# Graph attention with a residual norm: branch tests of the first two blocks made apart, other shares of work, a new order on every engine

## What was changed

Tests of the first two blocks were made 512 columns wide for both blocks at once, in 16 steps of four chunks; now each block has its own 16 steps, 256 columns wide. The last two blocks keep their 16 steps of 512. So there are 48 steps, 17 of them on VectorE (6 of 32 before). ScalarE makes the weight products of 11 of 16 groups of nodes (5 before). h goes through four PSUM banks up to group 9 (5 before). Two waits are added. TensorE, ScalarE, VectorE and the loads get a new order; the order lists are cut here.

```diff
--- before.py
+++ after.py
@@ -32,6 +32,7 @@
 
 HALF = 4
 NH = NC // HALF
+STEPS = 3 * NH
 
 NADJ = 3
 NV = 4
@@ -45,12 +46,12 @@
 COL_S, COL_D, COL_Z, COL_BIG, COL_NEG = range(NW)
 
 
-H_ON_ACT = (1, 2, 3, 4, 5, 6, 7, 8, 9, 10, 11, 12, 13, 14, 15)
-PRODUCTS_ON_ACT = (2, 5, 7, 9, 12)
-
-H_FOUR = 6
-
-DVE_HALVES = (3, 4, 6, 8, 10, 13)
+H_ON_ACT = (0, 1, 3, 4, 5, 6, 7, 8, 9, 10, 11, 12, 13, 14, 15)
+PRODUCTS_ON_ACT = (3, 4, 5, 7, 8, 9, 10, 11, 12, 13, 15)
+
+H_FOUR = 10
+
+DVE_TESTS = (2, 4, 6, 8, 10, 16, 17, 19, 21, 25, 34, 35, 36, 38, 39, 40, 47)
 
 THR = 1e-4
 SLOPE = 0.2
@@ -279,13 +280,20 @@
         def by_chunk(buffer, k):
             return buffer.rearrange("p (c m) -> p c m", m=BLOCKS[block(k)[0]])
 
-        def halves_before(half, on_dve):
-            return sum((h in DVE_HALVES) == on_dve for h in range(half))
-
-        def half_of(k):
+        def tests_before(step, on_dve):
+            return sum((h in DVE_TESTS) == on_dve for h in range(step))
+
+        def tests_of(k):
 
             n, _ = block(k)
-            return FIRST[n] // PAIR * NH + -(-(chunks_of(k)[-1] + 1) // HALF)
+            return min(n, 2) * NH + -(-(chunks_of(k)[-1] + 1) // HALF)
+
+        def test_places(step):
+
+            if step < 2 * NH:
+                n = step // NH
+                return 0, step % NH * HALF, slice(FIRST[n], FIRST[n] + BLOCKS[n])
+            return 1, step % NH * HALF, slice(0, PAIR)
 
         def products_before(p):
             return sum(q not in PRODUCTS_ON_ACT for q in range(p))
@@ -328,11 +336,13 @@
             sp.dma_start(W_sb[:], W).then_inc(w_loaded, 16)
             for q in range(1, 8):
                 load_x(q)
+            for k in range(0, 9):
+                load_adj(k)
             sp.dma_start(id_sb[:], ident).then_inc(id_loaded, 16)
-            for k in range(0, 20):
+            for k in range(9, 26):
                 load_adj(k)
             sp.dma_start(xN[:], x.rearrange("(t p) f -> p t f", p=P)).then_inc(xb_loaded, 16)
-            for k in range(20, 32):
+            for k in range(26, 32):
                 load_adj(k)
             for j in range(OWN):
                 sp.wait_ge(out_ready, j + 1)
@@ -347,6 +357,7 @@
             pe.wait_ge(wa_copied, 1)
 
             def rows_of_s(half):
+                pe.wait_ge(xT_loaded[0], 16)
                 if half == 1:
 
                     pe.wait_ge(d_out, NXP)
@@ -366,6 +377,8 @@
             def group_h(p):
                 if p == 0:
                     pe.wait_ge(w_loaded, 16)
+                if p % 2 == 0:
+                    pe.wait_ge(xT_loaded[p // 2], 16)
 
                 wait_copies(pe, last_h((h_bank_no(p),), p))
                 for c in range(QUAD):
@@ -406,7 +419,7 @@
 
                     wait(pe, acc_summed, tile_of(n, TILES[n] - 1) - 3)
                 else:
-                    wait(pe, upper_act, halves_before(2 * NH, False))
+                    wait(pe, upper_act, tests_before(STEPS, False))
                     wait(pe, zl_ready, n)
                 for t in range(TILES[n]):
                     last = nc.tensor.transpose(row_ps(n)[:, t, :], stat_sb[:, t * P:(t + 1) * P], id_sb[:])
@@ -416,7 +429,7 @@
                 pe.wait_ge(row_step, (n + 1) * ROW_STEPS)
 
                 if n < 2:
-                    wait(pe, upper_act, halves_before(NH, False) if n == 1 else 0)
+                    wait(pe, upper_act, tests_before(2 * NH, False) if n == 1 else 0)
                 else:
                     pe.wait_ge(above_ready, BASE[n - 1])
                 for t in range(TILES[n]):
@@ -457,95 +470,99 @@
 
             rows_of_d(0)
             rows_of_s(0)
+            rows_of_d(1)
+            rows_of_s_again()
+            rows_of_d(2)
             group_h(0)
-            rows_of_d(1)
-            rows_of_d(2)
-            rows_of_s_again()
             rows_of_d(3)
+            rows_of_d(4)
             group_h(1)
-            rows_of_d(4)
-            group_h(2)
             rows_of_d(5)
             rows_of_d(6)
-            group_h(3)
+            group_h(2)
             rows_of_d(7)
-            group_h(4)
+            for k in range(3, 6):
+                group_h(k)
             rows_of_s(1)
-            for k in range(0, 3):
+            for k in range(6, 9):
+                group_h(k)
+            stats(0)
+            group_h(9)
+            stats(1)
+            group_h(10)
+            group_h(11)
+            stats(2)
+            stats(3)
+            group_h(12)
+            for k in range(4, 8):
                 stats(k)
-            group_h(5)
-            stats(3)
-            group_h(6)
-            group_h(7)
-            stats(4)
-            group_h(8)
-            stats(5)
-            group_h(9)
-            group_h(10)
-            stats(6)
-            for k in range(11, 14):
-                group_h(k)
-            stats(7)
+            sums_to_rows(0)
+            group_h(13)
             group_h(14)
-            sums_to_rows(0)
+            threshold(0)
             stats(8)
             stats(9)
             group_h(15)
-            threshold(0)
-            for k in range(10, 13):
-                stats(k)
             main_unit(0, 0)
-            main_unit(0, 1)
-            main_unit(0, 2)
-            main_unit(0, 3)
-            main(0, 4, 0)
+            main(0, 1, 0)
...
@@ -561,20 +578,19 @@
         def _(act):
             act.preload_act_table_set("natural_log_exp_and_others")
 
-            def test_upper(half):
-                pair, first = half // NH, half % NH * HALF
+            def test_upper(step):
+                pair, first, rows = test_places(step)
                 act.wait_ge(s_made, pair + 1)
                 if pair == 0:
-                    act.wait_ge(d_turned, half // 2 + 1)
-                elif any(h >= NH for h in DVE_HALVES):
+                    act.wait_ge(d_turned, first // PER + 1)
+                else:
 
                     act.wait_ge(s_copied, 2)
-                if pair == 1:
-
-                    act.wait_ge(h_ready, max(half - NH + 1, OWN // QUAD))
+
+                    act.wait_ge(h_ready, max(first // QUAD + 1, OWN // QUAD))
                 for c in range(first, first + HALF):
-                    last = nc.scalar.activation(C_pair[pair][:, c, :].bitcast(fp8), s_rows[pair][:], ACT.Relu, scale=BIG,
-                                                bias=tab[:, c, COL_BIG:COL_BIG + 1], saturate=False)
+                    last = nc.scalar.activation(C_pair[pair][:, c, rows].bitcast(fp8), s_rows[pair][:, rows], ACT.Relu,
+                                                scale=BIG, bias=tab[:, c, COL_BIG:COL_BIG + 1], saturate=False)
                 last.then_inc(upper_act, 1)
 
             def test_above(n, u, quarter):
@@ -618,6 +634,8 @@
                 act.wait_ge(y_made, j + 1)
                 nc.scalar.activation(En[:, j % RING, :], Y[:, j % RING, :], ACT.Relu, scale=-1.0).then_inc(neg_made, 1)
                 act.wait_ge(neg_made, j + 1)
+
+                wait(act, r2_made, j + 1 - RING)
                 nc.scalar.activation(Ex[:, j % RING, :], En[:, j % RING, :], ACT.Exp, scale=-1.0).then_inc(ex_ready, 1)
 
             def above_unit(n, u):
@@ -634,97 +652,119 @@
                 nc.scalar.activation(At[:], argA, ACT.Exp, bias=exp_bias[:, 2:3])
                 nc.scalar.activation(Ct[:], argC, ACT.Exp, bias=exp_bias[:, 3:4]).then_inc(own_exps, 1)
 
-            for k in range(0, 3):
-                test_upper(k)
+            test_upper(0)
+            test_upper(1)
+            test_upper(3)
             test_upper(5)
+            copy_h(0)
             test_upper(7)
             test_upper(9)
-            test_upper(11)
-            test_upper(12)
-            test_upper(14)
+            copy_h(1)
+            for k in range(11, 16):
+                test_upper(k)
+            test_upper(18)
             node_exps()
-            test_upper(15)
-            for k in range(1, 7):
+            test_upper(20)
+            for k in range(3, 7):
                 copy_h(k)
+            test_upper(22)
+            for k in range(7, 11):
+                copy_h(k)
+            test_upper(23)
+            copy_h(11)
             row_exps()
-            test_upper(16)
-            copy_h(7)
-            copy_h(8)
-            test_upper(17)
-            copy_h(9)
-            copy_h(10)
-            test_upper(18)
-            copy_h(11)
-            test_upper(19)
+            test_upper(24)
+            copy_sums(0)
             copy_h(12)
+            test_upper(26)
+            log_mantissa(0)
+            test_upper(27)
             copy_h(13)
-            copy_sums(0)
-            test_upper(20)
-            copy_h(14)
-            test_upper(21)
-            copy_h(15)
-            log_mantissa(0)
-            test_upper(22)
             above_unit(0, 0)
             above_unit(0, 1)
...
+            test_upper(32)
+            log_mantissa(1)
+            test_above(0, 6, 2)
+            test_above(0, 6, 3)
```

(276 more changed lines are left out.)

217 lines of the change are left out of this document (74 added, 143 removed).

## The program it belongs to

```python
h = x @ W
e = leaky_relu((h @ a_src)[:, None] + (h @ a_dst)[None, :], 0.2)
valid = (adj > 0) & (h.sum(axis=1) != 0)[None, :]
att = where(valid, softmax(where(valid, e, -1e9), axis=1), 0.0)
L = valid.sum(axis=1); top = att.max(axis=1)
attention = where(att >= 1e-4, att, 0.0) * L[:, None]
attention = where((top > 1e-4)[:, None], attention, 0.0)
out = layernorm(x + elu(h + attention @ h))
```

## Where the time went without the edit

| what | value |
|---|---|
| median of 3 runs | 227.12 us (227.07 to 227.85) |
| the profiled execution | 227.19 us, its span 225.3 us on the slowest core, 218.6 to 225.3 us over all |
| TensorE matmul busy | 170.5 us (76%) |
| VectorE busy | 167.6 us (74%) |
| ScalarE busy | 178.4 us (79%) |
| mean granted TensorE clock by core | 0.902 to 0.932 |
| read from HBM | 38.47 MB, 173 GB/s over the span |

### One profiled run, no edit

The page is one execution under the profiler, slowest core; times in us unless marked ns, Lnnn a source line. Parts: engine busy times, 40 slices in busy tenths (PEclk is TensorE's granted clock), DMA queues, the critical chain, the costliest instruction groups (busy, mean ns, idle before and its releaser), DMA issues.

```text
span 225.3 us, 4615 instructions; the slowest of 8 cores (218.6 to 225.3 us)
## 1 busy us (share of the span) xinstructions
PE 170.5 (76%) x1752; PEld 137.3 (61%) x1752; DVE 167.6 (74%) x346; ACT 178.4 (79%) x439; POOL 14.1 (6%) x29
## 2 busy tenths in 40 slices
PE   1598206493591389998599966998899999999980
PEld 0245104382570268877268755887688898888870
DVE  0179999899997799967999589789996325843044
ACT  2099998979889999987599948978889969997011
POOL 7000200000000000000000001400011000300002
PEclk9999956969769569999769999999999999999997
DMA  3999969995198980089986999938200000000000
GB/s 51 309 308 334 317 212 265 313 291 180 70 236 320 247 314 7 0 275 301 291 322 191 265 310 304 390 113 281 74 0 25 1 0 4 12 16 0 0 3 23
DMA packets 8550, 39.29 MB, mean 174 GB/s; under 512 B 976, under 2 KB 3408, under 8 KB 4432
## 3 DMA queue, kind: packets, MB, share of 16 engines
q1 hardware_dynamic: 8528, 39.00, 54.5%
HBM read 38.47 MB, written 0.52 MB: 173 GB/s over the span
## 4 chain that ended last, share of the span: by engine, by line
DVE 32%; PE 31%; DMA 19%; issue 9%; ACT 7%; SPq 0%; POOLq 0%; DVEq 0%; POOL 0%; ACTq 0%
PE acc L444 26%; DMA adj<-adj 16%; DVE V L750 7%; DVE WBD L804 5%; DVE C L768 4%; ACT xT_all L576 4%; DVE WBD L796 4%; DMA xT_all<-xT 3%; DVE C L849 2%; DVE C L776 2%; PE stat L392 2%; ACT above L589 1%; DVE T L857 1%; DVE xT_all L776 1%; PE rows L362 1%
## 5 line engine op out<-in xcount | busy, mean ns | idle before, releaser
L444 PE MATMUL acc<-WBD,T 128*128 128x256 bf16 x512 | 115.2, 276 | 0.0
L589 ACT ACTIVATE above<-rows,tab 128x256 fp8e4<-128x256 f32 x256 | 95.4, 657 | 5.7 <-PE rows L423 5.7
L444 PE MATMUL acc<-WBD,C 128*128 128x256 bf16 x256 | 59.3, 280 | 3.0 <-DVE T L857 2.1
L444 PE MATMUL acc<-WBD,xT_all 128*128 128x256 bf16 x256 | 56.1, 273 | 0.0
L444 PEld LDWEIGHTS acc<-WBD,T 128*128 128x128 fp8e5 x512 | 50.7, 99 | 6.2
L750 DVE TENSOR_SCALAR V<-adj 128x2048 uint8<-128x2048 int32 x32 | 38.8, 1223 | 11.2 <-DMA adj<-adj 10.5
L392 PE MATMUL stat<-V,WS 128*32 128x256 fp8e5 x256 | 15.3, 323 | 32.4 <-DVE C L776 15.4
L576 ACT ACTIVATE xT_all<-rows,tab 128x512 fp8e4<-128x512 f32 x64 | 39.6, 822 | 0.0
L444 PEld LDWEIGHTS acc<-WBD,C 128*128 128x128 fp8e5 x256 | 25.7, 100 | 9.9 <-DVE T L857 2.4
L576 ACT ACTIVATE C<-rows,tab 128x512 fp8e4<-128x512 f32 x40 | 23.6, 832 | 9.1 <-PE rows L353 9.1
L392 PEld LDWEIGHTS stat<-V,WS 128*32 128x32 bf16 x256 | 5.3, 104 | 38.7 <-DVE C L776 16.4
(11 more groups left out here) (93 smaller groups left out, 155.5 us busy)
## 6 DMA issues: line engine op xcount, KB each, us to landing
adj<-adj SPq DMA_DIRECT2D x32, 1024.0 KB, 8.8
xT_all<-xT SPq DMA_DIRECT2D x8, 512.0 KB, 10.6
xN<-x SPq DMA_DIRECT2D x1, 512.0 KB, 12.8
out<-xN SPq DMA_DIRECT2D x8, 64.0 KB, 1.6
accS<-WT SPq DMA_DIRECT2D x1, 64.0 KB, 1.8
W_sb<-W SPq DMA_DIRECT2D x1, 64.0 KB, 6.0
id_sb<-ident SPq DMA_DIRECT2D x1, 64.0 KB, 13.2
a_sb<-a_cols SPq DMA_DIRECT2D x1, 1.0 KB, 2.1
```

The lines of the kernel that those rows point to most:

```text
L444: last = nc.tensor.matmul(acc_of(j)[:, side * 2 * F:(side + 1) * 2 * F], masks[:, i, t * P:(t + 1) * P].bitcast(fp8e5), moving[:, c, side, :],
L589: last = nc.scalar.activation(by_chunk(above[:, k % NA], k)[:, i, :].bitcast(fp8), thr[n][:, 0:BLOCKS[n]], ACT.Relu, scale=-BIG, bias=tab[ ...
```

## Measured

Faster: a run takes 1.6% less time than it did.

The changed kernel takes 223.69 us (median of 4 runs, 222.92 to 224.34) against 227.24 us before, a ratio of 0.9838 with a 95% interval of 0.98 to 0.9875: 3.6 us or 1.6% less, a small gain, but clear of its interval. The span of its slowest core is 222.1 us, over all cores 217.1 to 222.1 us.

What follows compares the result with a forecast made beforehand. Three engines share the work nearly evenly; the start of TensorE's main matmuls and the gaps after it set the end. Gain only from order: 227.1 - 6 = 221; predicted 220.5 us, range 213 to 227.

Steps and rivals of the forecast that it cites:

- ScalarE's load stays within about 1 us: ScalarE, whole kernel: branch tests fall from 64 to 55 us, six more products add 10 us.
- VectorE gains 2 to 10 us: VectorE, whole kernel: six products fewer (-7.4 us); tests go from 9.9 us to 11.5 wide plus 8 to 16 narrow.
- The first test against the threshold moves from 71.55 us to 66 to 68 us, and the first main matmul by 5 to 7 us: Block 0: narrow steps about 1.0 us less each, six to eight on ScalarE's path; added product copies take part back.
- wide tests 32 and on: ScalarE after the first main matmul: 9 us more work left than before, so less slack against TensorE's matmuls.
- I expect 5 to 7 us kept: End of the kernel: 5 to 7 us of the earlier main-matmul start remain, 227.1 - 6 = 221 us.
- The way to the other side: Blocks 1 and 2: packed wide tests make ScalarE the limit, TensorE stops between units, end at 230 us; slower given 0.17.

## Review

### Why the prediction was right in its direction and range, and where it missed

The main cause of the measured gain (227.24 to 223.69 us) is that the branch tests of block 0 no longer carry block 1's columns, so the sums of block 0 are ready earlier. With that split undone alone, and every order and share of work kept, the kernel took 226.61 us, a ratio of 1.0009 to the kernel before against 0.9838 with it, and VectorE read the finished sums at 62.06 us in place of 58.85 us (66.90 us in the kernel before). The orders are made for narrow steps, so this says what the split is worth inside them, not that the new orders are worth nothing under others. That the 3.2 us in the sums are what turns into the 3.9 us at the end is argued from these two numbers; no run moved the sums alone.

The forecast of 220.5 us lay 3.2 us below the measured time and inside its range of 213 to 227. Part of that is luck, for two errors pulled opposite ways: the start came 10 to 12 us earlier and not 5 to 7, and 3.6 us of it were kept and not nearly all. All of the real start kept would have given some 216 us, by an estimate from these numbers.

- **ScalarE's load stays within about 1 us.** The busy time went from 178.4 to 180.5 us. A product instruction kept its 0.29 us.
- **VectorE gains 2 to 10 us.** It gained 6.0 us (167.6 to 173.6). The narrow test, priced between half and all of 0.41 us, cost 0.285 us.
- **The first test against the threshold moves from 71.55 us to 66 to 68 us, and the first main matmul by 5 to 7 us.** Undersized: the tests began at 63.52 us, and the first main matmul moved by 12.2 us between the slowest cores, 80.5 to 68.3 us. The prediction counted narrow against wide steps on ScalarE. It left out that the kernel before puts the conversions and branch masks of units 10 to 12 ahead of its first cut: VectorE waited there twice for loads, 2.4 us in all, and cut at 78.15 us, though the first tests against the threshold had begun at 71.55 us. With that part of the order changed alone in the kernel before, its first main matmul came 3.5 us earlier in the mean of four cores, and the kernel took 226.1 us, a ratio of 0.9965 whose interval reaches 1.0.
- **ScalarE has 9 us more left behind that start, "wide tests 32 and on".** The size is about right and the reason isn't: ScalarE was busy for 129.2 us after its first test against the threshold (63.5 us), before for 121.1 us (71.5 us), 8.1 us more. But nine wide steps are left there in both kernels; what is more are four narrow steps of block 1 and one group of products.
- **"I expect 5 to 7 us kept" (of the earlier start).** This is the step that failed: 3.6 us were kept, of twice the start that it reckoned with. By matmuls started, the changed kernel led by 9.5 us at 130 us and by 3.7 us at 160 us. In between TensorE stood still for 5.0 us in one piece (147.5 to 152.5 us) behind the branch masks of unit 24, for VectorE was waiting for the load of unit 26 until 150.5 us. But the pause alone doesn't explain the loss: over these 30 us TensorE was idle for 7.1 us, and in the kernel before, in shorter pieces, for 5.0 us. On these two cores, the slowest, more was lost by the clock, 0.89 of full speed in the mean against 1.00, about 3.3 us; over all eight cores it was 2.9 us by idle time and 1.7 us by the clock. It was 1.2 of 2.4 GHz twice: for some 16 main matmuls between 139.1 and 142.5 us, after 3.8 us without a main matmul, 2.1 us of them idle, and again from just after the pause until 156 us (a mean of 0.73 over 150 to 156 us, against 1.00 just before the pause). The first 16 main matmuls after the pause took 2.90 us against 1.85 us. The Trainium skill, in "TensorE: Matmul & The Clock Gate" (Part 1: The HAM clock gate), says that an idle TensorE falls to half its clock and gets it back by work; the trace agrees for the pause: those 16 started 0.21 us apart at first and 0.11 us at the end.
- **Loads as the limit were not in the sum at all.** With the loads of units 16 to 31 cut to a quarter the changed kernel took 217.2 us and the kernel before 219.53 us. So they cost about 5.0 and 6.4 us. They bind both; but with both lowered the change is worth 2.3 us, no more, so they aren't the reason that the gain is small. The load behind the long wait shared its 17.75 us with others still queued, among them the 512 KB of the residual input, which the change had put just ahead of it; what that place costs was not measured. The Trainium skill, in "HBM Reference" (Specifications (TRN2)), says that the two cores of a domain share its bandwidth and that a benchmark of loads wants both at work. In this case all eight cores read at once and no core was run alone, so no run here shows the share.
- **The way to the other side: ScalarE becomes the limit in blocks 1 and 2 and ends the kernel at 230 us.** It became the second limit, not the first. With nine ScalarE steps at half width, 6.9 us less busy time, the changed kernel took 221.77 us (0.981 against 0.9838, with intervals that overlap); with the small loads as well it took 214.35 us against 217.2 us with small loads alone, 1.6% in the ratios. In the kernel before the same step brought 0.7%, not clear of its interval. With both limits lowered in both kernels the change is worth 4.2 us; what takes the rest of the lead stays open.

### What to carry to other kernels

An early lead of the last engine is a loan: count at several times how much of its work has been started, and the stretch where the lead shrinks is where to look for the limit (here 9.5 us at 130 us, 3.7 us at 160 us). Look there at idle time and at the granted clock apart: on the slowest core 3.3 us of the loss were clock and 2.1 us idle time. When taking load off an engine changes nothing, take the limit in front of it away first and try again: 6.9 us less of ScalarE brought nothing measurable alone and 3.5 us behind small loads. And test a limit in both kernels, for one that costs both alike doesn't explain the difference between them.

### What the runs showed that was not expected

- With full loads the DMA share of the changed kernel falls to 0.3 between 100 and 120 us, and still smaller late loads (26.7 in place of 39.3 MB) made it 5.0 us faster: reading stands still while the buffers are full, and is short of time afterwards.
- Conversions moved up in the list by one or two places took 2.4 us off the longest wait and brought new waits of 4.5 us in total for the sums, for 0.4% that isn't clear of the interval.
- A pause of 5.0 us on TensorE brought 1.05 us more on the next 16 main matmuls and 0.56 us more on the 32 matmuls of sums ahead of them (1.66 us, against 0.55 us for 16).
- Neighbouring cores (0 and 1, 2 and 3, and so on) don't end together, and the metric is the slowest of eight. In 19 executions of the kernel before they ended 6.5 us apart in the mean, in four of the changed kernel 3.2 us. The mean over all eight cores fell from 220.6 us in those 19 to 219.3 us, less than the slowest core did (224.8 to 221.9 us; medians, from different sittings). So part of the gain is that the cores end closer together. With the late loads at a quarter the distances are 3.4 us in the kernel before and 1.9 us in the changed one, so these loads have a share in them; why one core of two gets more time out of them no run shows.
